# A third context buffer, keys from two-part operands, and projections placed singly between the scores

## The edit

There are three context buffers in place of two, and block n uses buffer n modulo 3. The context of block b + 4 is loaded, and split into its parts, in step b (before, b + 3 was loaded and b + 2 was split). The key weights are split as well, and from block 4 on the keys are the sum of three products of two-part operands, 362 columns wide; blocks 0 to 3 keep the plain float32 product. The layers share one set of projection weight buffers. On TensorE the step is reordered: score and transposed score go in pairs, and single products of the query, output and key projections are put between pairs; all values of a block are at the end of a step. ScalarE's and VectorE's lists follow this order.

```diff
+NCTX = 3
+NRAW = 4
...
-        w_attn = [{n: sb(f"w{n}{l}", [P, KT, D]) for n in "qko"} for l in range(2)]
+        w_attn = {n: sb(f"w{n}", [P, KT, D]) for n in "qko"}
...
+                [(f"cT{p}", [P, KT, NKT * P], F32) for p in range(NCTX)] + [("wv", [P, KT, D], F32)],
+                [(f"cTl{p}", [P, KT, NKT * P], F32R) for p in range(NCTX)] + [("wvl", [P, KT, D], F32R)])
+        cT, cTl = ([T[f"{n}{p}"] for p in range(NCTX)] for n in ("cT", "cTl"))
+        cTh = [asb(f"cTh{p}", [P, KT, NKT * P], F32R) for p in range(NCTX)]
+        wvh, wkh, wkl = (asb(n, [P, KT, D], F32R) for n in ("wvh", "wkh", "wkl"))
+        wvl = T["wvl"]
+        w_attn["v"] = T["wv"]
...
         def v_parts(l, n):
-            return START + l * (B + 1) + n + 2
+            return START + l * (B + 2) + n + 3
 
         def ctx_width(l, n):
-            return NKT * P if l == 0 and isinstance(n, int) and n < 2 else S2
+            return NKT * P if l == 0 and n < NCTX else S2
...
-                    sp.wait_ge(a["v_ready"], START + 2 * (n - 1))
+                    sp.wait_ge(a["v_ready"], START + 2 * (n - NCTX + 1))
                     sp.sem_inc(s_held, 1)
-                sp.dma_start(cT[p][:, :, 0:S2], io["ctxT"][n]).then_inc(d["ctx"][p], 16)
+                sp.dma_start(cT[n % NCTX][:, :, 0:S2], io["ctxT"][n]).then_inc(d["ctx"][p], 16)
...
             def step(l, b, u, i, has_ctx, has_k, weights=None):
-                if has_ctx and b > 0:
-                    ctx_load(l, b + 3, 1 - u, False)
                 if l == 1 and u == 0 and 2 <= b <= 12:
                     q_store(l, b // 2 + 1)
+                if b + 4 < B:
+                    ctx_load(l, b + 4, u, False)
...
             def ctx_high(l, n, p, idx):
                 act.wait_ge(sd["ctx"][p], 16 * (idx + 1))
-                c = ctx_width(l, n)
+                c, p = ctx_width(l, n), n % NCTX
                 nc.scalar.activation(cTh[p][:, :, 0:c], cT[p][:, :, 0:c], ACT.Copy).then_inc(sc_hi, 1)
 
             def split_first(l):
 
                 act.wait_ge(s_wa[l]["v"], WATTN[l])
-                nc.scalar.activation(wvh[:, :, :], w_attn[l]["v"][:, :, :], ACT.Copy).then_inc(sc_hi, 1)
+                nc.scalar.activation(wvh[:, :, :], w_attn["v"][:, :, :], ACT.Copy).then_inc(sc_hi, 1)
+                act.wait_ge(s_wa[l]["k"], WATTN[l])
+                nc.scalar.activation(wkh[:, :, :], w_attn["k"][:, :, :], ACT.Copy).then_inc(sc_hi, 1)
...
             def step(l, b, u, i, has_o, has_k, has_2, has_b):
                 if has_b:
-                    v_copy(l, b + 1, 1 - u, 0)
+                    for part in range(2):
+                        v_copy(l, b + 1, 1 - u, part)
                 exps(l, b, 0, range(NKT))
-                if has_b:
-                    v_copy(l, b + 1, 1 - u, 1)
+                exps(l, b, 1, (0,))
                 if has_o:
                     copy_on(l, b - 1)
                 if l == 1 and u == 1 and b <= 11:
                     pair_first((b + 3) // 2, 6)
-                exps(l, b, 1, range(NKT))
+                exps(l, b, 1, (1, 2))
+                if has_b:
+                    exps(l, b, 2, (0,))
                 if l == 1 and u == 0 and b <= 10:
                     norm_pair(Q1, (b + 4) // 2)
                 if l == 0 and u == 1 and b >= 3:
                     norm_pair(F0, (b - 3) // 2)
                 if l == 0 and u == 0 and b >= 4:
                     score_pair((b - 4) // 2)
-                if has_2:
-                    ctx_high(l, b + 2, u, i + 1)
                 if not has_b:
                     if l == 0:
                         high_piece(2)
...
                 k_first(l, 2, 1)
                 k_second(l, 2)
+                ctx_high(l, 2, 0, l * IB + 1)
...
+                ctx_high(l, 3, 1, l * IB + 1)
                 step(l, 0, 0, l * IB, False, True, True, True)
...
+                nc.vector.tensor_tensor(wkl[:, :, :], w_attn["k"][:, :, :], wkh[:, :, :].bitcast(F32),
                                         ALU.subtract).then_inc(sc_lo, 1)
 
             def ctx_low(l, n, p):
                 dve.wait_ge(sc_hi, v_parts(l, n))
-                dve.wait_ge(sa[l]["k_ready"], START + KT * (n + 1))
-                c = ctx_width(l, n)
+                if n < NRAW:
+                    dve.wait_ge(sa[l]["k_ready"], START + KT * (n + 1))
+                c, p = ctx_width(l, n), n % NCTX
                 nc.vector.tensor_tensor(cTl[p][:, :, 0:c], cT[p][:, :, 0:c], cTh[p][:, :, 0:c].bitcast(F32),
...
                     if has_o and h == 2:
                         divide(l, b - 1)
-                    if has_o and h == 8:
+                    if has_o and h == 10:
                         add_attention(l, b - 1)
                 if has_b:
                     split_max(l, b + 1)
                 if has_k:
                     k_rest(l, b + 3, 0)
-                if has_2:
-                    ctx_low(l, b + 2, u)
+                if b == 0:
+                    ctx_low(l, 3, 1)
+                if b + 4 < B:
+                    ctx_low(l, b + 4, u)
...
+                ctx_low(l, 2, 0)
...
-            def project_pair(j, bank):
+            def project_pair(j, bank, m, k):
                 q = sq[j % 2]
-                pe.wait_ge(sn["xT"], START + NORMS[Q1] + j + 1)
-                if j == 1:
-                    pe.wait_ge(sq[0]["rest1"], START + KT * JQ + 1)
+                if m == 0 and k == 0:
+                    pe.wait_ge(sn["xT"], START + NORMS[Q1] + j + 1)
+                    if j == 1:
+                        pe.wait_ge(sq[0]["rest1"], START + KT * JQ + 1)
+                x = mm(ps[:, bank, m * 2 * S:(m + 1) * 2 * S], w_attn["q"][:, k, m * P:(m + 1) * P],
+                       xT[:, k, 2 * j * S:2 * (j + 1) * S], start=k == 0, stop=k == KT - 1)
+                if m == KT - 1 and k == KT - 1:
+                    x.then_inc(q["ready"], 1)
+
+            def project_whole_pair(j, bank):
                 for m in range(KT):
                     for k in range(KT):
-                        x = mm(ps[:, bank, m * 2 * S:(m + 1) * 2 * S], w_attn[1]["q"][:, k, m * P:(m + 1) * P],
-                               xT[:, k, 2 * j * S:2 * (j + 1) * S], start=k == 0, stop=k == KT - 1)
-                x.then_inc(q["ready"], 1)
+                        project_pair(j, bank, m, k)
...
             def project_k(l, n, p, idx, m, ks=range(KT)):
                 a, d = sa[l], sd
-                if m == 0 and 0 in ks:
+                if m == 0 and 0 in ks and n < NRAW:
                     pe.wait_ge(d["ctx"][p], 16 * (idx + 1))
                 if 0 not in ks:
                     pass
...
                         pe.wait_ge(a["k_rest1"], START + KT + m + 1)
                 elif n == 1:
                     pe.wait_ge(a["v_copied"], START + m + 1)
+                if n >= NRAW and m == 0 and 0 in ks:
+                    pe.wait_ge(sc_lo, v_parts(l, n))
+                cols = slice(m * P, (m + 1) * P)
                 for k in ks:
-                    x = mm(ps[:, key_bank(l, n, m), 0:S2], w_attn[l]["k"][:, k, m * P:(m + 1) * P], cT[p][:, k, 0:S2],
-                           start=k == 0, stop=k == KT - 1)
+                    if n < NRAW:
+                        x = mm(ps[:, key_bank(l, n, m), 0:S2], w_attn["k"][:, k, cols], cT[n % NCTX][:, k, 0:S2],
+                               start=k == 0, stop=k == KT - 1)
+                    else:
+                        c = n % NCTX
+                        x = split_mm(ps[:, key_bank(l, n, m), 0:S2 + 1], (wkh[:, k, cols], wkl[:, k, cols]),
+                                     (cTh[c][:, k, 0:S2 + 1], cTl[c][:, k, 0:S2 + 1]), k == 0, k == KT - 1)
                 if KT - 1 in ks:
                     x.then_inc(a["k_ready"], 1)
 
...
                     pe.wait_ge(sc_lo, v_parts(l, n))
 
                 rows = slice(t * P, (t + 1) * P)
-                x = split_mm(ps[:, 4 + t // 2, (t % 2) * D:(t % 2 + 1) * D], (cTh[p][:, k, rows], cTl[p][:, k, rows]),
-                             (wvh[:, k, :], wvl[l][:, k, :]), k == 0, k == KT - 1)
+                c = n % NCTX
+                x = split_mm(ps[:, 4 + t // 2, (t % 2) * D:(t % 2 + 1) * D], (cTh[c][:, k, rows], cTl[c][:, k, rows]),
+                             (wvh[:, k, :], wvl[:, k, :]), k == 0, k == KT - 1)
                 if t > 0 and k == KT - 1:
...
-            def project_o(l, b):
+            def project_o(l, b, ks=range(KT)):
                 a = sa[l]
-                pe.wait_ge(a["onT_copied"], START + b + 1)
-                for k in range(KT):
-                    x = mm(ps[0:S, 7, D:2 * D], onT[:, k, :], w_attn[l]["o"][:, k, :], start=k == 0, stop=k == KT - 1)
-                x.then_inc(a["wo"], 1)
+                if 0 in ks:
+                    pe.wait_ge(a["onT_copied"], START + b + 1)
+                for k in ks:
+                    x = mm(ps[0:S, 7, D:2 * D], onT[:, k, :], w_attn["o"][:, k, :], start=k == 0, stop=k == KT - 1)
+                if KT - 1 in ks:
```

(165 more changed lines are left out.)

2 lines of the change are left out of this document (removed).

## What the kernel has to compute

```python
def attention(x, ctx, Wq, Wk, Wv, Wo):       # per block, layernorm(x) ahead of it
    q, k, v = split_heads(x @ Wq), split_heads(ctx @ Wk), split_heads(ctx @ Wv)
    scores = einsum('bhqd,bhkd->bhqk', q, k) / sqrt(16)   # layer 0 also masks and has biases
    attn = softmax(scores)
    return einsum('bhqk,bhkd->bqhd', attn, v).reshape(b, s, 256) @ Wo
x = x + tanh(g_xattn[0]) * attention(layernorm(x), ctx, ...)
x = x + tanh(g_ffn[0]) * experts(layernorm(x))
x = x + tanh(g_xattn[1]) * attention(layernorm(x), ctx, ...)
x = x + tanh(g_ffn[1]) * feed_forward(layernorm(x))
```

## Where the time went without the edit

| what | value |
|---|---|
| median of 3 runs | 856.67 us (852.61 to 860.66) |
| the profiled execution | 856.41 us, its span 854.3 us |
| TensorE busy, matmul | 774.2 us (91%) |
| VectorE busy | 579.1 us (68%) |
| ScalarE busy | 470.9 us (55%) |
| granted clock of TensorE, mean | 0.967 |

### Profiler output for the unedited kernel

One profiled execution on the slowest core, in us unless ns is written; L12 is line 12 of the kernel. 1 busy time (PEld: TensorE's weight loads), 2 busy tenths in 40 slices (PEclk: granted clock), 3 DMA queues, 4 the chain that ended last, 5 costly groups with the idle time before them and its releaser, 6 DMA issues.

```text
span 854.3 us, 22303 instructions
## 1 busy us (share of the span) xinstructions
PE 774.2 (91%) x7992; PEld 600.8 (70%) x7992; DVE 579.1 (68%) x1773; ACT 470.9 (55%) x1012; POOL 213.4 (25%) x212
## 2 busy tenths in 40 slices
PE   4879999999999888899997689999999999888996
PEld 2547777777777665479985467777777776567995
DVE  4777777777787675575445778788888778564332
ACT  3346666656655565336663246566667665654553
POOL 3454122124232315600006443233222111000000
PEclk9899999999999999799999769999999999899999
DMA  8798877868876804623325878887978886000001
GB/s 199 152 223 215 165 174 159 163 147 171 173 171 139 211 26 120 193 81 108 123 84 130 178 147 172 183 181 164 196 179 176 197 191 146 2 1 1 20 19 39
DMA packets 153756, 117.87 MB, mean 138 GB/s; under 512 B 81565, under 2 KB 145161, under 8 KB 153641
## 3 DMA queue, kind: packets, MB, share of 16 engines
q1 hardware_dynamic: 146400, 107.93, 55.3%
q0 software_dynamic: 4096, 6.57, 3.1%
q10 hardware_dynamic: 3152, 1.96, 1.0%
HBM read 76.17 MB, written 38.30 MB: 134 GB/s over the span
## 4 chain that ended last, share of the span: by engine, by line
PE 70%; DVE 10%; ACT 5%; issue 5%; DMA 4%; SPq 2%; ACTq 1%; POOL 1%; another core or an unknown queue 0%; DVEq 0%
PE ps L1961 20%; PE ps L2105 8%; PE ps L2079 8%; PE ps L2128 6%; PE ps L2138 6%; PE ps L2124 3%; PE ps L2162 3%; PE ps L2399 2%; DVE mx L1578 2%; DMA scr_q<-qp 2%; DVE ps L1574 2%; ACT prob L1016 2%; PE ps L2428 1%; PE ps L2032 1%; PE ps L2148 1%
## 5 line engine op out<-in xcount | busy, mean ns | idle before, releaser
L1016 ACT ACTIVATE prob<-ps 128x400 f32<-128x400 f32 (+1 forms) x384 | 182.3, 499 | 92.3 <-PE ps L2128 79.8
L2105 PE MATMUL ps<-KS,QS 96*100 96x361 bf16 x512 | 166.0, 340 | 14.9 <-DMA QS<-qp 4.6
L1574 DVE CUSTOM_DVE_ANT_0 ps<-ps,biasq 100x361 f32<-100x361 f32 x256 | 135.4, 543 | 51.1 <-PE ps L2105 47.6
L1578 DVE TENSOR_REDUCE mx<-ps 100x1 f32<-100x361 f32 x256 | 127.2, 528 | 40.7 <-PE ps L2105 32.4
L2128 PEld LDWEIGHTS ps<-QS,KS 98*128 98x128 bf16 x1536 | 109.9, 101 | 50.8 <-issue 10.8
L2128 PE MATMUL ps<-QS,KS 98*128 98x100 bf16 x1536 | 134.6, 211 | 6.8 <-ACT prob L1016 3.8
L2079 PE MATMUL ps<-cT,wk 128*128 128x361 f32 x256 | 96.3, 486 | 7.9 <-PEq L2370 6.8
L2105 PEld LDWEIGHTS ps<-KS,QS 96*100 96x100 bf16 x512 | 64.3, 127 | 50.2 <-DVE mx L1578 14.4
L726 POOL TENSOR_TENSOR kp<-kr,kp 128x722 bf16<-128x722 f32 x32 | 48.7, 1523 | 184.6 <-ACT kp L987 184.4
L2138 PE MATMUL ps<-prob,V 128*17 128x100 f32 (+1 forms) x3072 | 79.8, 252 | 0.2 <-issue 0.2
L2138 PEld LDWEIGHTS ps<-prob,V 128*17 128x17 f32 (+1 forms) x3072 | 64.4, 98 | 12.6 <-issue 9.0
(11 more groups left out here) (225 smaller groups left out, 1605.3 us busy)
## 6 DMA issues: line engine op xcount, KB each, us to landing
scr_k<-kp SPq DMA_DIRECT2D x93, 180.5 KB
KS<-scr_k SPq DMA_DIRECT2D x62, 270.8 KB, 3.7
cT<-in_ctxT SPq DMA_DIRECT2D x32, 361.0 KB
KS<-scr_k SPq DMA_DIRECT2D x62, 180.5 KB, 4.0
QS<-scr_q SPq DMA_DIRECT2D x60, 150.0 KB, 4.5
KS<-scr_k SPq DMA_DIRECT2D x62, 90.2 KB, 4.2
scr_q<-qp SPq DMA_DIRECT2D x42, 100.0 KB, 4.5
xg<-scr_x SPq DMA_DIRECT2D x32, 128.0 KB
```

The lines of the kernel that those rows point to most:

```text
L1016: nc.scalar.activation(prob[0:KROWS[t], t, hg, :], ps[0:KROWS[t], c % 2, 0:HQ * S], ACT.Exp).then_inc(a["exp"], 1)
L1574: nc.vector.tensor_tensor_reduce(ps[0:S, banks[h % len(banks)], 0:S2], ps[0:S, banks[h % len(banks)], 0:S2], biasq[p][:, :], 1.0, -3.0e38, ...
L1578: nc.vector.reduce_max(mx[:, h:h + 1], ps[0:S, banks[h % len(banks)], 0:S2], axis=AX.X).then_inc(a["max"], 1)
L2105: mm(ps[0:S, banks[h % len(banks)], 0:S2], QS[p][0:SROWS, h, :], KS[p][0:SROWS, h * S2:(h + 1) * S2], start=True, stop=True).then_inc(a["s ...
```

## Measured

New time over old: 1.0358, so slower.

The changed kernel takes 885.11 us (median of 10) against 854.75 us for the kernel before, a ratio of 1.0358 (95% interval 1.0317 to 1.0399). It is slower by 3.6%, where 834 us was forecast. The profiled execution took 890.44 us, 5 us over the median, so differences read from the traces come out somewhat larger than those of the medians.

What follows compares the result with a forecast made beforehand. The prediction took TensorE, busy nearly throughout the 32 attention steps, as the bound, with hidden waits for VectorE's maxima. From 856.7 us, minus 11 (keys), minus 15 (order), plus 3 (splits), it forecast about 834 us, range 820 to 849.

Steps and rivals of the forecast that it cites:

- 11 us of shorter key products: TensorE, blocks 4 to 15 of both layers: three part products save 0.11 to 0.12 us per product, four a step, 24 steps.
- 15 us given back by the new order: TensorE's steps: key and output products between pairs fill waits for VectorE's maxima, 0.5 us back per step over 30 steps.
- 3 us of added splits: One more weight split (about 1 us) and two context splits moved into each prologue (0.8 to 0.9 us each).
- The step that failed: Context splits on ScalarE and VectorE: they exist already for the values and only move, so no cost was counted.
- hidden waiting: TensorE's stream within a step, before the change: adding it up leaves 1.0 to 1.5 us of waiting for maxima.
- The way named to the other side: Longer tail starves VectorE, 16 maxima set the step: 0.4 us more over 30 steps, about 868 us; slower by over 1%: 0.04.

## Afterwards

### Why the prediction was wrong

The forecast was 834 us (820 to 849), from 11 us of shorter key products, 15 us given back by the new order and 3 us of added splits. Measured were 885.11 against 854.75 us, a ratio of 1.0358.

**The main cause was not in the sum.** The change makes ScalarE split the context of block b + 4 in step b, in which it is also loaded, where before a context was loaded a step ahead of its split. And it puts the load behind the six stores of the next queries in SyncE's list. In layer 1's steps 2, 4, 6, 8 and 10 ScalarE waits 4.6, 5.5, 6.4, 5.3 and 4.2 us for the load, 26.0 us in all, with probabilities behind it in its list. In the one of them that was looked at closely (5.5 us), the stores take 3.2 us to issue and the load then 7.7 us to land; TensorE, busy for 2.40 of 6.00 us, afterwards runs part of the rest at 1.2 GHz (granted clock 0.69 over 5.6 us). With the load put ahead of the stores, and nothing else changed, the kernel took 855.9 us, a ratio to the kernel before of 0.998 (0.9942 to 1.0018), and the same five steps 77.8 us instead of 110.4 us: 32.6 us, of which 26.0 us are the waits. The remaining 6.6 us were not taken apart; the low clock behind a wait is part of them.

The Trainium skill, DMA: Bandwidth & Descriptors, section Queues, rings and completion order, says that SyncE and ScalarE each own one ring on every DMA engine and that on each DMA engine descriptors are consumed in ring order. The two landings agree with it: 7.7 us behind the stores, at most 5.5 us ahead of them, with a DMA share of 1.16 in both. The Trainium skill, TensorE: Matmul & The Clock Gate, Part 1: The HAM clock gate, says that this gate lets the array run at 1.2 or at 2.4 GHz, by how busy it has been recently. The trace agrees: three part products take 0.91 us after the wait and 0.50 us elsewhere.

**The step that failed** is the one that put the moved splits at nothing: the splits of the contexts on ScalarE and VectorE "exist already for the values and only move". Their work is the same, but what they wait for is not: the split moved two blocks ahead and the load only one, so the whole step that lay between load and use was lost. What the runs showed in its place is the 26.0 us of waits for the load, and 3.8% of the kernel's time (ratio 1.0358 against 0.998). The forecast followed the engines and never the transfer that feeds them.

**The shorter keys were right, in size and in effect.** A plain float32 product of 361 columns holds TensorE for 0.61 us, three part products of 362 columns for 0.50 us. With the load in its good place and the keys made by one plain product of the context's high part (its low part left out), the kernel took 867.94 us (1.0108) instead of 855.9 us (0.998): 1.3%, 11 us, as forecast.

**The second step that failed is the 15 us that the new order was to give back.** With the late load and the shorter keys both taken away, the rest of the change costs 9 us (ratio 1.0108, 1.0072 to 1.0145). Some 3 us of that were forecast as added splits; the other 6 us are a loss where a gain of 15 us was forecast. By the traces, steps 1 to 13 of layer 0 are 3.1 us longer than in the kernel before (226.9 against 223.8 us), steps 1 to 14 of layer 1 2.6 us (223.8 against 221.3 us), and step 14 of layer 0 1.9 us (18.9 against 17.0 us); in this last one TensorE waits 2.3 us for a load of queries, which it did not in the kernel before.

The forecast reckoned with 1.0 to 1.5 us of hidden waiting in each step and counted 0.5 us of it back, from a sum that it does not show. The waits for VectorE's maxima that the trace of the kernel before shows come to 4.1 us in the whole run, in 13 times (waits of TensorE: us in total, times, longest):

```profile
PE ps L2105 <- DVE mx L1574: 3.0, 6, 1.8
PE ps L2105 <- DVE mx L1578: 1.1, 7, 0.2
```

In the changed kernel with the load ahead of the stores they come to 15.5 us, in 38 times:

```profile
PE ps L2134 <- DVE mx L1586: 8.2, 19, 1.8
PE ps L2134 <- DVE mx L1590: 7.3, 19, 0.5
```

So these waits did not become shorter with the new order, they grew by 11.4 us. In steps 1 to 13 of layer 0 and 1 to 14 of layer 1 together, TensorE was idle for 15.0 us in the kernel before and for 20.6 us with the load ahead. In layer 0 the first four pairs of a step (a score and a group of transposed scores) now follow each other with nothing between, where a maximum costs VectorE about 0.6 us a score and a pair costs TensorE 0.5 us, and the last three maxima stand in series ahead of their transpose. With the maxima shortened by leaving out the bias and the mask, steps 1 to 13 of layer 0 lost only 3.3 us, so the maxima are one part of it. No run changed the order alone; what else it costs stays open.

**The added work in the prologue came near to the forecast.** In three kernels whose work is the same up to there (the changed one, the one with the load ahead, and that with plain keys) the first step of layer 0 ends at 74.6, 73.4 and 75.0 us against 70.5 us, 2.9 to 4.4 us later, where 3 us were forecast for both layers. In layer 1 nothing of it is seen: from the last transpose of the maxima in layer 0 to the end of layer 1's first step it is 192.7 us with the load ahead, against 195.0 us before.

**The way named to the other side, maxima of VectorE that run back to back and set the step, was not the main cause.** In the slow steps VectorE waited itself: it was busy for 1.99 of the 6.00 us of one wait. But the longer waits for maxima just told are of this kind, and they are part of why the new order gave nothing back.

### What to carry to other kernels

When a change moves the use of a loaded tile to an earlier place, write down for each step when its transfer is issued, what stands ahead of it in the issuing list, and when the first reader comes up; a third buffer does not help if load and first use end up in the same step. Put a load that an engine whose list runs in order will wait for ahead of stores that nobody waits for soon: here that one exchange was worth 3.8%. Before a reordering is credited with time, look up how much waiting of the kind that it removes the trace shows: here it was 4.1 us for the maxima, and 15 us were counted back. Look also at what stands behind the waiting instruction. With the split moved behind the copy of the maxima in ScalarE's list, the same late load cost 0.4 us of waiting, but then the split itself came too late for VectorE and cost 12 us.

### What was unexpected of the hardware

Six DMA issues of SyncE took 3.2 us, 0.53 us each, in which it issued nothing else. A load of 361 KB took 7.7 us when 600 KB of stores had been issued just ahead of it and at most 5.5 us when the same stores followed it, with a DMA share of 1.16 over the transfer in both cases. And a product split in three parts was cheaper for TensorE than the plain float32 one: 0.50 us for three times 362 columns against 0.61 us for 361 columns in two passes, in spite of three weight loads instead of two.
